# Two cross-attention layers on eight cores: first max row of each half issued by ScalarE, output rows in two parts, opening loads as steps of the list

## The chip, the cores and the metric

The kernel runs on the 8 cores of one Trainium2 chip. Each core works on 4 of the 32 batches, and no core waits for another. The metric is the device time in microseconds (us) of the slowest core; before the change the median of three runs is 302.35 us (302.13 to 303.14).

## What is computed

Two cross-attention layers, one behind the other, on `x` (32 batches of 112 rows by 320) with a context of 375 tokens by 512 for each batch. Both have 20 heads of 16 and share this form; the first one takes the first 77 tokens as text and 298 as image tokens, the second takes the last 8 as image tokens and 367 as text.

```python
q, k, v = heads(x @ Wq), heads(text @ Wk), heads(text @ Wv)
text_out = softmax(q @ k.T / 4) @ v
# layer 0: the image scores get a term that all heads share, and their result a factor for each row
sem = (softmax(x @ Wq @ (text @ Wk).T / 4) @ text) @ ip.T / 4
ip_out = side * (softmax(q @ k_ip.T / 4 + 0.5 * sem) @ v_ip)
# layer 1: the image scores get a mask made of boxes
ip_out = softmax(q @ k_ip.T / 4 + mask) @ v_ip
x = (text_out + ip_out) @ Wout + bout + x
```

## The kernel before, in words

**A list sets the order.** `ORDER` is a written list of steps such as `0.max.1.4` (batch, kind, layer, further numbers). Each engine walks the list and issues, in that order, its own part of each step; so one list fixes the order on TensorE (PE), VectorE (DVE), ScalarE (ACT), GpSimd (POOL) and of the transfers that SyncE (SP), POOL and ACT issue. `begin.` ahead of a step means that PE does the first half of its matmuls there, and the rest where the step itself stands. Steps of two batches are interleaved.

**Steps of a batch.** `ctx` splits the context into a high and a low part (three pieces), `weight.n` does so for one of eight weight matrices (batch 0 only: ACT casts the high part, line 532, DVE or POOL subtracts to get the low part, lines 718 and 951). Products of split operands have three terms for each block (line 1007). `kt`, `k.lay.m`, `v.lay.u`, `q.lay` are keys of text, keys, values and queries; `tp`, `tpn`, `tpT`, `gram`, `sem`, `semT` make the shared term of layer 0. `qs.lay.j` and `ks.lay.j` issue three transfers each (line 383), which stack high and low parts of queries or keys of a quarter of the heads in `q_st` and `k_st`. `max.lay.h` (line 1121) computes scores of a head to find each row's maximum on DVE (lines 794 to 799); `mT.lay.half` transposes the maxima of 12 or 8 heads, ACT copies them to `max_rows` (line 523), and `stack_max` issues two transfers (lines 403, rows for image and text) that put them into `q_st` as rows of their own, so that `exp.lay.g.c` (line 1137) gets scores with the maximum taken off. In layer 0 DVE adds the shared term (line 811) and ACT takes the exponential (line 603); in layer 1 ACT reads the scores itself (line 609). `pv.lay.g` multiplies by the values (line 1160), `oT` transposes the results back (line 1017), DVE divides and adds text and image parts (lines 823 to 842).

**Output.** `hsT.lay` transposes the 112 rows of `hs` in three chunks of 128 columns, ACT copies all three at once to `rowT` (line 549), `out.lay` is the product with `Wo` (three chunks, six matmuls), and DVE adds the residual (line 855). After layer 0, `xT.1` transposes the row again for `q.1`; after layer 1, `store` writes it out (line 621).

**Banks.** `Ring` deals PSUM banks in the order of the list: three in front (`kt`, `k`, `v.0`, `q.0`, `gram`, `tp`, `sem`, `exp` and so on), three at the back (`max`, `mT`, `oT`, `hsT`, `out`, `xT`, `q.1`). A step waits until the step that had its bank before has been read.

**Opening.** Sixteen halves of weights (`load_weight(n)`, line 431) go through seven staging places, four in `prob`, three in `wo`; half n, from 7 on, waits until n - 6 halves have been split. SP issues in a fixed order: context of batch 0, halves 0 to 3, `consts` (line 437), 4, 5, `x` (line 424), `Wq` of layer 0 (line 441), halves 6 to 11; halves 12 to 15 are `load` steps of the list. Both `Wo` go into the staging places once all weights are split (`wo`, line 492). `next` loads context and `x` of the next batch (lines 421, 424). `weight_lo_done` counts DVE's splits.

```python
def load_weight(n):
    if n >= STAGES:
        sp.wait_ge(weight_lo_done, n - STAGES + 1)
...
elif kind == "mT":
    for n in range(2):
        if MAX_ROWS_BY[n] == "SP":
            stack_max(sp, b, *step[1:], n)
```

Steps named in this text, as they stand in the list before: `0.q.0 0.v.0.0 0.gram.0 0.v.0.1 ... 0.tp.0`; on POOL `0.ks.0.2 ... 0.weight.5 ... 0.ks.0.3`; on SP `0.ks.1.0 0.ks.1.1 0.wo.0 0.ks.1.2`, and `1.mT.0.0 1.ks.1.0 1.masked 1.mT.0.1 1.ks.1.1 1.ks.1.2 1.ks.1.3 2.next`. The functions that the change touches, and those that call them:

Of the kernel before, what the change touches and what calls it, by code (L numbers as in the profile page):

```python
# [51 lines left out]
0.ctx.0.0 0.ctx.0.1 0.qs.0.0 0.weight.0 0.ctx.0.2 0.warm.0 0.ks.0.0 0.weight.1 0.kt.0 0.weight.2 0.k.0.0 0.k.0.1 0.weight.3  # L52
0.k.0.2 0.weight.4 0.q.0 0.v.0.0 0.gram.0 0.v.0.1 0.tp.0 0.tpn.0 0.begin.v.0.2 0.tpT.0 0.v.0.2 0.sem.0 0.semT.0 0.max.0.0
0.load.15 0.max.0.1 0.max.0.8 0.ks.0.1 0.max.0.9 0.max.0.2 0.ks.0.2 0.max.0.3 0.weight.5 0.max.0.10 0.begin.k.1.0 0.qs.0.1
0.max.0.11 0.max.0.4 0.load.13 0.begin.v.0.3 0.max.0.5 0.ones.0 0.qs.0.2 0.qs.0.3 0.v.0.3 0.load.12 0.max.0.6 0.load.14
0.max.0.7 0.max.0.16 0.ks.0.3 0.k.1.0 0.mT.0.0 0.weight.6 0.max.0.17 0.begin.k.1.1 0.max.0.18 0.max.0.19 0.max.0.12 0.k.1.1
0.max.0.13 0.weight.7 0.begin.v.1.0 1.next 0.max.0.14 0.max.0.15 0.v.1.0 0.begin.v.1.1 0.mT.0.1 0.ip.1 0.masks.0 0.v.1.1
0.v.1.2 0.ipk.1 0.mask.1 0.residual.0 0.exp.0.0.0 0.exp.0.0.1 0.exp.0.0.2 0.exp.0.1.0 0.ks.1.0 0.exp.0.1.1 0.exp.0.1.2
0.ks.1.1 0.exp.0.2.0 0.pv.0.0 0.exp.0.2.1 0.exp.0.2.2 0.pv.0.1 0.exp.0.3.0 0.exp.0.3.1 0.ipkT.1 0.wo.0 0.exp.0.3.2 0.pv.0.2
0.exp.0.4.0 0.exp.0.4.1 0.exp.0.4.2 0.ks.1.2 1.ctx.0.0 0.pv.0.3 1.ctx.0.1 0.ks.1.3 0.pv.0.4 0.oT.0.0 0.wq.1 0.extra 0.oT.0.1  # L60
0.oT.0.2 0.kip 1.ctx.0.2 0.masked 1.kt.0 0.ipv.1 0.hsT.0 1.qs.0.0 0.qs.1.0 0.qs.1.1 1.v.0.0 0.out.0 1.q.0 0.xT.1 1.k.0.0
0.q.1 1.k.0.1 1.k.0.2 0.qs.1.2 1.v.0.1 0.max.1.0 0.max.1.8 1.tp.0 1.begin.v.0.2 0.max.1.2 0.max.1.10 1.tpn.0 1.v.0.2
0.qs.1.3 0.max.1.4 1.gram.0 1.ks.0.0 0.max.1.6 0.max.1.16 1.qs.0.1 1.ks.0.1 1.begin.v.0.3 0.max.1.18 1.qs.0.2 1.v.0.3
0.max.1.12 1.tpT.0 0.mT.1.0 0.max.1.14 1.sem.0 1.begin.k.1.0 0.mT.1.1 1.max.0.0 1.max.0.1 1.k.1.0 1.max.0.8 1.begin.k.1.1
1.max.0.9 1.k.1.1 1.max.0.2 0.exp.1.0.0 0.exp.1.0.1 1.max.0.3 0.exp.1.0.2 0.exp.1.1.0 1.max.0.10 1.ks.0.2 0.exp.1.1.1
1.max.0.11 0.exp.1.1.2 1.max.0.4 0.pv.1.0 0.exp.1.2.0 1.max.0.5 1.max.0.6 0.exp.1.2.1 1.max.0.7 1.semT.0 0.exp.1.2.2
1.qs.0.3 1.max.0.16 0.pv.1.1 1.max.0.17 0.exp.1.3.0 1.max.0.18 0.exp.1.3.1 0.exp.1.3.2 1.max.0.19 0.pv.1.2 1.mT.0.0 1.ks.1.0
1.max.0.12 1.masked 0.exp.1.4.0 0.exp.1.4.1 1.max.0.13 0.exp.1.4.2 1.max.0.14 1.max.0.15 0.pv.1.3 0.pv.1.4 1.mT.0.1 0.oT.1.0
1.exp.0.0.0 0.oT.1.1 1.exp.0.0.1 1.ks.1.1 1.exp.0.0.2 1.v.1.0 1.exp.0.1.0 1.exp.0.1.1 1.exp.0.1.2 0.oT.1.2 1.begin.v.1.1
1.exp.0.2.0 1.ks.0.3 1.pv.0.0 1.ks.1.2 1.pv.0.1 1.exp.0.2.1 1.ks.1.3 1.exp.0.2.2 1.exp.0.3.0 1.v.1.1 0.hsT.1 1.exp.0.3.1  # L70
1.exp.0.3.2 1.exp.0.4.0 1.pv.0.2 1.exp.0.4.1 1.exp.0.4.2 0.out.1 1.pv.0.3 1.pv.0.4 1.oT.0.0 0.store.1 1.oT.0.1 1.residual.0
1.oT.0.2 2.q.0 1.kip 2.next 1.hsT.0 1.v.1.2 2.qs.0.0 2.qs.0.1 2.ctx.0.0 2.ctx.0.1 1.out.0 2.ctx.0.2 2.kt.0 1.xT.1 2.k.0.0
1.qs.1.0 1.qs.1.1 1.q.1 2.k.0.1 2.k.0.2 2.v.0.0 2.ks.0.0 2.tp.0 1.extra 1.max.1.0 1.max.1.8 2.gram.0 1.max.1.2 2.begin.v.0.1
2.tpn.0 1.max.1.10 2.v.0.1 1.max.1.4 2.tpT.0 1.max.1.6 2.begin.v.0.2 1.max.1.16 1.qs.1.2 2.qs.0.2 2.sem.0 1.max.1.18
1.mT.1.0 2.v.0.2 1.max.1.12 1.max.1.14 2.begin.k.1.0 2.k.1.0 1.mT.1.1 2.max.0.0 2.max.0.1 1.qs.1.3 2.begin.k.1.1 2.qs.0.3
2.max.0.8 2.ks.0.1 2.k.1.1 2.max.0.9 1.exp.1.0.0 2.begin.v.0.3 2.max.0.2 2.v.0.3 2.max.0.3 1.exp.1.0.1 2.max.0.10 2.semT.0
1.exp.1.0.2 2.max.0.11 1.exp.1.1.0 3.next 2.max.0.4 2.max.0.5 2.ks.0.2 1.exp.1.1.1 1.exp.1.1.2 2.ks.0.3 2.max.0.6 1.pv.1.0
1.exp.1.2.0 2.max.0.7 2.max.0.16 1.exp.1.2.1 1.exp.1.2.2 2.max.0.17 1.pv.1.1 2.mT.0.0 1.exp.1.3.0 1.exp.1.3.1 2.max.0.18
2.max.0.19 1.exp.1.3.2 2.max.0.12 1.pv.1.2 2.max.0.13 2.kip 1.exp.1.4.0 1.exp.1.4.1 1.exp.1.4.2 2.max.0.14 2.max.0.15
1.pv.1.3 1.pv.1.4 2.exp.0.0.0 2.mT.0.1 2.exp.0.0.1 1.oT.1.0 2.exp.0.0.2 2.exp.0.1.0 1.oT.1.1 2.ks.1.0 2.v.1.0 2.exp.0.1.1  # L80
2.ks.1.1 2.exp.0.1.2 1.oT.1.2 2.exp.0.2.0 2.ks.1.2 2.exp.0.2.1 2.pv.0.0 3.qs.0.0 2.extra 2.ks.1.3 2.pv.0.1 2.begin.v.1.1
1.hsT.1 2.exp.0.2.2 2.exp.0.3.0 2.exp.0.3.1 2.v.1.1 1.out.1 3.qs.0.1 1.store.1 2.masked 2.exp.0.3.2 2.exp.0.4.0 2.pv.0.2
2.residual.0 2.exp.0.4.1 2.exp.0.4.2 2.v.1.2 2.pv.0.3 3.ctx.0.0 2.qs.1.0 2.pv.0.4 2.oT.0.0 2.oT.0.1 2.oT.0.2 3.q.0 2.qs.1.1
3.ctx.0.1 2.fill.1.303 2.hsT.0 2.qs.1.2 3.ctx.0.2 3.kt.0 2.out.0 2.fill.2.304 2.xT.1 3.k.0.0 2.q.1 3.k.0.1 3.k.0.2 3.v.0.0
2.max.1.0 2.max.1.8 3.gram.0 2.max.1.2 2.max.1.10 3.tp.0 2.max.1.4 3.tpn.0 3.begin.v.0.1 2.max.1.6 2.max.1.16 3.qs.0.2
3.v.0.1 2.max.1.18 2.qs.1.3 2.mT.1.0 3.tpT.0 2.max.1.12 3.sem.0 2.max.1.14 3.begin.k.1.0 2.mT.1.1 3.ks.0.0 3.max.0.0
3.ks.0.1 3.max.0.1 3.max.0.8 3.max.0.9 3.k.1.0 3.max.0.2 3.ks.0.2 3.qs.0.3 3.begin.v.0.2 3.max.0.3 3.max.0.10 3.begin.k.1.1
3.max.0.11 3.semT.0 3.max.0.4 3.max.0.5 3.v.0.2 3.max.0.6 3.max.0.7 3.k.1.1 2.fill.1.305 3.residual.0 3.mT.0.0 3.max.0.16
3.max.0.17 3.max.0.18 3.begin.v.0.3 3.ks.0.3 3.max.0.19 3.max.0.12 3.max.0.13 3.v.0.3 3.exp.0.0.0 3.kip 3.exp.0.0.1
3.max.0.14 3.max.0.15 3.exp.0.0.2 2.fill.10.90 3.mT.0.1 3.ks.1.0 3.exp.0.1.0 3.exp.0.1.1 3.exp.0.1.2 3.pv.0.0 3.exp.0.2.0  # L90
3.exp.0.2.1 3.exp.0.2.2 3.pv.0.1 3.ks.1.1 3.exp.0.3.0 3.exp.0.3.1 3.exp.0.3.2 3.pv.0.2 3.exp.0.4.0 3.exp.0.4.1 3.exp.0.4.2
3.pv.0.3 3.pv.0.4 3.oT.0.0 2.exp.1.0.0 3.oT.0.1 2.exp.1.0.1 3.oT.0.2 3.begin.v.1.0 3.hsT.0 2.exp.1.0.2 3.extra 3.masked
2.exp.1.1.0 3.out.0 3.xT.1 2.fill.1.313 2.exp.1.1.1 3.q.1 3.ks.1.2 3.v.1.0 2.exp.1.1.2 2.pv.1.0 3.ks.1.3 3.begin.v.1.1
3.v.1.1 3.v.1.2 2.exp.1.2.0 3.max.1.0 3.qs.1.0 3.max.1.8 2.pv.1.1 3.max.1.2 3.qs.1.1 3.qs.1.2 3.max.1.10 2.exp.1.2.1
3.max.1.4 2.exp.1.2.2 2.exp.1.3.0 3.max.1.6 2.pv.1.2 3.mT.1.0 2.exp.1.3.1 2.exp.1.3.2 3.max.1.16 3.max.1.18 2.exp.1.4.0
2.exp.1.4.1 2.pv.1.3 2.exp.1.4.2 3.max.1.12 3.max.1.14 3.exp.1.0.0 2.pv.1.4 3.exp.1.0.1 2.oT.1.0 3.mT.1.1 3.exp.1.0.2
3.exp.1.1.0 3.exp.1.1.1 2.oT.1.1 2.oT.1.2 3.exp.1.1.2 3.pv.1.0 3.exp.1.2.0 3.exp.1.2.1 3.qs.1.3 3.exp.1.2.2 3.pv.1.1
3.exp.1.3.0 3.exp.1.3.1 3.exp.1.3.2 3.pv.1.2 3.exp.1.4.0 3.exp.1.4.1 3.exp.1.4.2 2.hsT.1 3.pv.1.3 3.pv.1.4 3.oT.1.0 3.oT.1.1
3.oT.1.2 2.out.1 3.hsT.1 2.store.1 3.store.1 3.out.1 2.fill.7.324
# [1267 lines left out]
```

## Time and profile before

| | |
|---|---|
| three runs, median | 302.35 us (302.13 to 303.14) |
| profiled execution | 301.1 us |
| its span (slowest core, core 3) | 299.3 us |
| spans of the eight cores | 294.3 to 299.3 us |
| PE busy in the span | 277.2 us |
| DVE, ACT, POOL busy | 186.4, 137.8, 61.1 us |

The span runs from the first to the last instruction of a core; the time of the execution has a little more around it. An engine's busy time says how full it is, not whether it is waited for: that is told by the chain of work that ended last, by the lists of waits, and by the timeline, whose rows give the start and the length of an instruction or a merged group, and in brackets the idle time ahead of it with what ended that.

### The profile page before, as it was taken

To read this page: it belongs to the slowest core of one execution; us is meant where nothing else is said; L and a number is where in the kernel's file an instruction comes from. 1 tells how busy PE (TensorE), PEld (TensorE's weight loads), DVE (VectorE), ACT (ScalarE), POOL (GpSimd) and SP (SyncE) were. 2 spreads that over 40 slices of the span, in tenths; PEclk is the share of its full clock that TensorE was granted. 3 is DMA by queue.
4 is the path that set the end of the run, shared out by engine and by line. 5 is a ranking of instruction groups with operands and counts; after the bars stand their busy time and mean duration, and the time that the engine had idled before them with its cause. 6 is when DMAs were issued, how large, how long until landed. Compare 5 with 4: busy or idle time off the path is not lost.

```text
span 299.3 us, 7260 instructions; the slowest of 8 cores (294.3 to 299.3 us)
## 1 busy us (share of the span) xinstructions
PE 277.2 (93%) x2842; PEld 243.5 (81%) x2842; DVE 186.4 (62%) x573; ACT 137.8 (46%) x311; POOL 61.1 (20%) x109
## 2 busy tenths in 40 slices
...
DMA packets 22052, 32.10 MB, mean 107 GB/s; under 512 B 5596, under 2 KB 17338, under 8 KB 22011
## 3 DMA queue, kind: packets, MB, share of 16 engines
...
q10 hardware_dynamic: 1024, 1.15, 1.3%
q8 instruction: 23, 0.38, 0.5%
...
## 4 chain that ended last, share of the span: by engine, by line
PE 72%; DVE 9%; DMA 5%; SPq 5%; ACT 5%; issue 2%; POOL 1%; DVEq 0%; POOLq 0%
PE ring_banks L1007 42%; PE outputs_pair L1160 8%; PE ring_banks L1121 6%; PE ring_banks L1137 6%; PE ring_banks L1017 4%; DVE row_max L794 3%; SPq L383 3%; ACT prob L603 3%; DMA ctx_in<-in_ctxT_dram 2%; DMA xT_in<-in_xT_dram 2%; DVE prob L811 2%; PE ring_banks L1268 2%; PE outputs_pair L1121 1%; DMA k_st<-k_lo 1%; POOL w_lo L951 1%
## 5 line engine op out<-in xcount | busy, mean ns | idle before, releaser
L1007 PE MATMUL ring_banks<-w_hi,ctx_hi 128*125 128x320 f32 (+1 forms) x128 | 42.4, 331 | 5.0 <-issue 5.0
L1137 PE MATMUL ring_banks<-q_st,k_st 103*125 103x224 f32 x240 | 42.3, 291 | 2.0 <-DMA q_st<-max_rows 0.9
L1121 PE MATMUL ring_banks<-k_st,q_st 96*112 96x376 f32 (+1 forms) x130 | 38.1, 357 | 3.8 <-DMA q_st<-q_lo 1.8
L811 DVE TENSOR_TENSOR prob<-ring_banks,semT 125x448 f32<-125x448 f32 x60 | 34.2, 618 | 9.9 <-PE ring_banks L1137 8.5
L1007 PE MATMUL ring_banks<-w_lo,ctx_hi 128*125 128x320 f32 (+1 forms) x128 | 40.3, 315 | 0.0
L1007 PE MATMUL ring_banks<-w_hi,ctx_lo 128*125 128x320 f32 (+1 forms) x128 | 40.1, 313 | 0.0
L1137 PEld LDWEIGHTS ring_banks<-q_st,k_st 103*125 103x125 f32 x240 | 33.3, 188 | 7.8 <-issue 3.5
L1160 PE MATMUL outputs_pair<-prob,val 125*17 125x112 f32 x1280 | 37.3, 260 | 2.2 <-ACT prob L603 1.9
L603 ACT ACTIVATE prob<-prob 125x448 f32<-125x448 f32 x60 | 32.8, 577 | 12.2 <-DVE prob L811 12.2
L799 DVE CUSTOM_DVE_ANT_0 ring_banks<-ring_banks,sem_f 112x298 f32<-112x298 f32 x80 | 37.3, 466 | 0.0
L1160 PEld LDWEIGHTS outputs_pair<-prob,val 125*17 125x17 f32 x1280 | 28.5, 97 | 8.3 <-ACT prob L603 3.9
L383 POOL DMA_DIRECT2D q_st<-q_hi x16 | 8.8, 555 | 125.4 <-ACT q_hi L523 124.5
L609 ACT ACTIVATE prob<-ring_banks 125x448 f32<-125x448 f32 x60 | 29.5, 545 | 5.9 <-PE ring_banks L1137 5.5
L794 DVE TENSOR_REDUCE row_max<-ring_banks 112x2 f32<-112x734 f32 x25 | 22.9, 918 | 10.9 <-PE ring_banks L1121 10.7
L1007 PEld LDWEIGHTS ring_banks<-w_hi,ctx_hi 128*125 128x125 f32 (+1 forms) x128 | 23.8, 186 | 7.2 <-issue 6.1
L1121 PEld LDWEIGHTS ring_banks<-k_st,q_st 96*112 96x112 f32 (+1 forms) x130 | 20.7, 177 | 9.3 <-issue 4.3
L1007 PE MATMUL ring_banks<-ctx_hi,w_hi 128*128 128x298 f32 (+2 forms) x80 | 27.0, 337 | 0.0
L1007 PE MATMUL ring_banks<-ctx_lo,w_hi 128*128 128x298 f32 (+2 forms) x80 | 25.9, 323 | 0.0
L1007 PE MATMUL ring_banks<-ctx_hi,w_lo 128*128 128x298 f32 (+2 forms) x80 | 25.9, 323 | 0.0
L798 DVE TENSOR_REDUCE row_max<-ring_banks 112x1 f32<-112x77 f32 x80 | 18.6, 233 | 10.6 <-PE ring_banks L1121 10.4
L1007 PEld LDWEIGHTS ring_banks<-w_lo,ctx_hi 128*125 128x125 f32 (+1 forms) x128 | 23.9, 187 | 0.1
L1007 PEld LDWEIGHTS ring_banks<-w_hi,ctx_lo 128*125 128x125 f32 (+1 forms) x128 | 23.7, 185 | 0.1
(145 smaller groups left out, 478.7 us busy)
## 6 DMA issues: line engine op xcount, KB each, us to landing
...
```

Of the source, the lines that this page charges most:

```text
L383: queue.dma_start(words(st)[32 * third:32 * third + 32, j:PAIRS:QUADS, :], part[32 * quad:32 * quad + 32, 0:n, :])\
L603: nc.scalar.activation(dst, dst, ACT.Exp).then_inc(prob_done, 1)
L609: nc.scalar.activation(dst, bank(b, "exp", 1, g, c)[0:CT, 0:GROUP_W], ACT.Exp).then_inc(free(b, "exp", 1, g, c), 1)
L794: nc.vector.tensor_reduce(row_max[:, text:text + 2], t[0:S, :, IP1:T], AX_X, ALU.max)
L798: nc.vector.tensor_reduce(row_max[:, text:text + 1], t[0:S, IP0:T], AX_X, ALU.max)
L799: nc.vector.tensor_tensor_reduce(t[0:S, 0:IP0], t[0:S, 0:IP0], sem_f[:, 0:IP0], 1.0, LEAST, ALU.add, ALU.max, row_max[:, image:image + 1]) ...
L811: nc.vector.tensor_tensor(prob[0:CT, n % 2, c * GROUP_W:(c + 1) * GROUP_W].rearrange("p (h s) -> p h s", h=4), bank(b, "exp", 0, g, c)[0:C ...
L1007: last = nc.tensor.matmul(dst, *terms[t], start=(t == 0), stop=(t == n - 1))
L1017: last = nc.tensor.transpose(dst, src, identf[0:n, 0:n])
L1121: last = nc.tensor.matmul(t[0:S, 0:TP], q_st[place][0:rows, p, r * S:r * S + S], k_st[place][0:rows, p, :], start=True, stop=True)
L1137: last = nc.tensor.matmul(t[0:CT, r * PAIR_W:r * PAIR_W + PAIR_W], k_st[place][0:K_EXP, p, c * CT:c * CT + CT], q_st[place][0:K_EXP, p, :] ...
L1160: last = nc.tensor.matmul(pv[n % 2][32 * j:32 * j + PV_W, a * S:a * S + S], val[0:CT, place_of(b, lay), u, h * PV_W:h * PV_W + PV_W], prob ...
```

## The change

Four edits and a new list. The first of the two max rows is issued by ACT, right behind its own copy. `hsT` becomes two steps, chunks 0 and 1 (heads 0 to 15) and chunk 2 (heads 16 to 19); DVE adds text and image parts of the first 256 columns behind `oT.1` and of the last 64 behind `oT.2`; `out` gets a `begin.out` with the first four of its six matmuls. The fixed block of opening loads goes, and `load.n`, `consts`, `x`, `wq.0` become steps of the list. The list is laid out anew.

```diff
-MAX_ROWS_BY = ("SP", "SP")
+MAX_ROWS_BY = ("ACT", "SP")
...
+            if step[:2] == ("begin", "out"):
+                step = step[1:]
+            if step[0] in self.NO_BANK or (b,) + step in self.slot:
                 continue
...
+        def chunks_of(step):
+            return ((0, KC - 1), (KC - 1, KC))[step[2]] if step[0] == "hsT" else (0, KC)
...
             load(0)
-            for n in range(0, 4):
-                load_weight(n)
-            sp.dma_start(consts[:, :], c_const).then_inc(const_loaded, 16)
-            for n in range(4, 6):
-                load_weight(n)
-            load_x(0)
-            sp.dma_start(wq[:, 0], Wq[0]).then_inc(wq_loaded[0], 16)
-            for n in range(6, len(LOADS) - 4):
-                load_weight(n)
...
+                first, end = chunks_of(step)
                 act.wait_ge(*filled(b, *step))
-                copy(rowT[:, :, :], bank(b, *step)[:, 0:KC * S].rearrange("p (k s) -> p k s", k=KC)).then_inc(free(b, *step), 1)
+                copy(rowT[:, first:end, :], bank(b, *step)[:, first * S:end * S].rearrange("p (k s) -> p k s", k=end - first))\
+                    .then_inc(free(b, *step), 1)
...
-                if n == 2:
+                if n > 0:
                     dve.wait_ge(*freed(b, *step))
-                    for part, dst in zip(hs2, (hs[:, 0:MOST * DH], hs[:, MOST * DH:C])):
-                        last = nc.vector.tensor_tensor(dst, dst, part, ALU.add)
-                    last.then_inc(hs_done, 1)
+                    dst = (hs[:, 0:MOST * DH], hs[:, MOST * DH:C])[n - 1]
+                    nc.vector.tensor_tensor(dst, dst, hs2[n - 1], ALU.add).then_inc(hs_done, 1)
...
-            def output(b, lay):
-                evacuated(b, "hsT", lay)
+            def output(b, lay, half):
+                evacuated(b, "hsT", lay, half)
+                if half == 0:
+                    if b == 0:
+                        pe.wait_ge(wo_loaded[lay], 16)
+                    claim(b, "out", lay)
+                t = bank(b, "out", lay)
+                for k in range(*chunks_of(("hsT", lay, half))):
+                    last = nc.tensor.matmul(t[0:S, 0:C], rowT[:, k, :], wo[:, lay, k, :], start=(k == 0), stop=(k == KC - 1))
+                if half == 1:
+                    last.then_inc(full(b, "out", lay), 1)
```

The new list where it matters below. SP's opening, each entry as it follows on that queue: `load.1 load.2 consts load.0 load.5 load.3 load.8 load.4 x load.6 load.7 wq.0 load.9 qs.0.0 qs.0.1 load.10 qs.0.2 qs.0.3 load.11 load.12 load.13 load.14 mT.0.0 load.15 mT.0.1`. Further stretches of it:

```
... 0.v.0.0 0.q.0 0.gram.0 0.ks.0.2 0.v.0.1 0.tp.0 0.begin.v.0.2 ... 0.sem.0 0.max.0.0 0.max.0.1 ... 0.semT.0 0.max.0.2 0.weight.5 ... 0.v.0.3 ... 0.k.1.0
... 0.ks.1.0 ... 0.ks.1.1 ... 0.ks.1.2 ... 0.wo.0 0.ks.1.3 ...
... 1.q.0 0.masked 1.qs.0.2 0.begin.out.0 0.out.0 ... 0.q.1 1.k.0.2 0.qs.1.0 1.v.0.0 1.tp.0 0.max.1.0 ...
... 2.next 0.pv.1.0 ... 1.mT.0.0 ... 1.ks.1.0 ... 1.mT.0.1 ...
... 3.oT.0.0 3.oT.0.1 3.begin.v.1.0 2.exp.1.0.0 3.oT.0.2 2.exp.1.0.1 3.hsT.0.0 3.hsT.0.1 3.begin.out.0 3.ks.1.2 3.out.0 ...
3.oT.1.2 2.begin.out.1 2.out.1 3.hsT.1.0 2.store.1 3.hsT.1.1 3.store.1 3.begin.out.1 3.out.1 2.fill.7.324
```

## Rows read from the trace of the kernel before

**Rows 1.** The page, parts 1 and 4: busy time by engine; shares of the last chain.

```profile
PE 277.2 (93%) x2842; PEld 243.5 (81%) x2842; DVE 186.4 (62%) x573; ACT 137.8 (46%) x311; POOL 61.1 (20%) x109
...
PE 72%; DVE 9%; DMA 5%; SPq 5%; ACT 5%; issue 2%; POOL 1%; DVEq 0%; POOLq 0%
```

**Rows 2.** Stretches, columns PE, PEld, DVE, ACT, POOL busy (instructions), clock, DMA share, GB/s.

```profile
136.00:216.00 80.00, 79.94 (x814) 73.79 (x813) 49.40 (x145) 38.64 (x89) 12.05 (x24) 1.00 0.37 91
```

**Rows 3.** Waits of PE: waited for what, us in total, times, longest us.

```profile
PE ring_banks L1121 <- DMA q_st<-q_lo: 1.8, 1, 1.8
PE ring_banks L1137 <- DMA q_st<-max_rows: 0.9, 1, 0.9
PE ring_banks L1007 <- DMA xT_in<-in_xT_dram: 0.9, 1, 0.9
```

**Rows 4.** Stretches, PE alone: length, PE busy (instructions), granted clock, DMA share, GB/s.

```profile
34.70:38.50 3.80, 1.52 (x7) 1.00 1.05 230
...
39.10:42.70 3.60, 3.60 (x14) 0.53 0.88 231
```

**Rows 5.** Timeline of the opening: first and fourth of ACT's casts, DVE's first splits.

```profile
8.40 0.72 ACT L532 CAST w_hi<-prob 128x640 fp32r<-128x640 f32 x1 [0.36 <-DMA prob<-in_w_k_text_dram]
...
10.82 1.55 DVE L718 TENSOR_TENSOR w_lo<-prob,w_hi 128x640 fp32r<-128x640 f32 x2
...
11.68 0.72 ACT L532 CAST w_hi<-prob 128x640 fp32r<-128x640 f32 x1 [0.22 <-DMA prob<-in_w_k_ip_dram]
```

**Rows 6.** Tile ctx_in between 48 and 54 us: its one load, issue to landing.

```profile
DMA to landing us min/median/max: 4.3/4.3/4.3
```

**Rows 7.** Line 431, the weight halves, first 40 us: issue to landing.

```profile
DMA to landing us min/median/max: 6.4/9.1/14.4
```

**Rows 8.** Timeline: DVE's last part of q.0, PE's first matmul of v.0.1.

```profile
27.79 0.50 DVE L777 SCALAR_TENSOR_TENSOR q_all_lo<-ring_banks,q_all_hi 128x336 fp32r<-128x336 f32 x1
...
28.39 0.38 PE L1007 MATMUL ring_banks<-w_hi,ctx_hi 128*125 128x320 f32 x1 [1.54 <-issue]
```

**Rows 9.** Timelines of SP, POOL and PE around the first maxima.

```profile
28.32 0.83 SPq L383 DMA_DIRECT2D q_st<-q_lo  x1
...
38.17 1.55 POOL L951 TENSOR_TENSOR w_lo<-wo,w_hi 128x640 fp32r<-128x640 f32 x1
...
38.51 0.73 PE L1121 MATMUL ring_banks<-k_st,q_st 96*112 96x376 f32 x3 [1.76 <-DMA q_st<-q_lo]
```

**Rows 10.** Tile max_rows: its transfers' issue, ns min/median/max; chain: second load of batch 2.

```profile
L403 SPq DMA_DIRECT2D q_st<-max_rows x32: 636/737/900, 47.0 to 282.6; - x32
...
128.93 0.53 SPq L421
```

**Rows 11.** Timeline of the end: ACT's issue of a store.

```profile
294.22 0.33 ACTq L621 DMA_DIRECT2D out_dram<-x_mid  x1
```

**Rows 12.** Timeline: both loads of Wo on SP, first output step on PE.

```profile
70.09 1.15 SPq L492 DMA_DIRECT2D wo<-in_Wo_dram  x2
...
75.80 1.78 PE L1007 MATMUL ring_banks<-wo,rowT 128*112 128x320 f32 x6
```

**Rows 13.** Tile in_Wo_dram: issue to landing of the two loads.

```profile
DMA to landing us min/median/max: 4.6/5.6/6.6
```

**Rows 14.** Timeline of PE: starts of tp.0 and its successor, of 1.k.0.1 and its successor.

```profile
30.22 0.20 PE L1007 MATMUL ring_banks<-k_hi,q_all_hi 128*112 128x78 f32 x1
...
31.04 0.39 PE L1007 MATMUL ring_banks<-w_hi,ctx_hi 128*125 128x320 f32 x1
...
83.45 0.39 PE L1007 MATMUL ring_banks<-ctx_hi,w_hi 128*128 128x298 f32 x1
...
85.22 0.42 PE L1007 MATMUL ring_banks<-ctx_hi,w_hi 128*128 128x376 f32 x1
```

**Rows 15.** Timeline of PE: transposes of the output rows and the output product, batch 3.

```profile
256.02 0.51 PE L1017 MATMUL ring_banks<-consts,hs 112*128 112x112 f32 x3 [0.68 <-DVE hs L842]
...
257.06 1.87 PE L1007 MATMUL ring_banks<-wo,rowT 128*112 128x320 f32 x6
```

More of the change, by code:

```diff
@@ L51 @@
 ORDER = """
[L52 to L99, printed above, removed]
+0.ctx.0.0 0.ctx.0.1 0.weight.0 0.ctx.0.2 0.warm.0 0.weight.1 0.kt.0 0.load.1 0.weight.2 0.load.2 0.consts 0.load.0 0.ks.0.0
@@ new lines @@
+0.weight.7 0.max.0.13 0.max.0.14 0.begin.v.1.0 0.max.0.15 0.v.1.0 0.begin.v.1.1 0.load.15 0.mT.0.1 0.ip.1 0.masks.0 1.next
+0.v.1.1 0.v.1.2 0.wq.1 0.ipk.1 0.mask.1 0.exp.0.0.0 0.ks.1.0 0.exp.0.0.1 0.exp.0.0.2 0.exp.0.1.0 0.ks.1.1 0.exp.0.1.1
+0.exp.0.1.2 0.residual.0 0.exp.0.2.0 0.ks.1.2 0.pv.0.0 0.exp.0.2.1 0.exp.0.2.2 0.pv.0.1 0.exp.0.3.0 0.exp.0.3.1 0.ipkT.1
+0.exp.0.3.2 0.pv.0.2 0.wo.0 0.ks.1.3 0.exp.0.4.0 0.exp.0.4.1 0.exp.0.4.2 1.ctx.0.0 1.qs.0.0 0.pv.0.3 0.pv.0.4 0.extra
+1.qs.0.1 0.oT.0.0 0.oT.0.1 1.ctx.0.1 1.ctx.0.2 0.oT.0.2 1.kt.0 0.ipv.1 0.hsT.0.0 0.hsT.0.1 1.q.0 0.masked 1.qs.0.2
@@ new lines @@
+0.begin.out.1 1.exp.0.4.2 0.out.1 1.masked 1.pv.0.3 1.pv.0.4 1.oT.0.0 1.oT.0.1 2.qs.0.1 0.store.1 1.oT.0.2 1.residual.0
+2.q.0 1.kip 1.hsT.0.0 1.qs.1.0 1.v.1.2 1.qs.1.1 1.hsT.0.1 1.begin.out.0 2.ctx.0.0 2.ctx.0.1 2.qs.0.2 1.out.0 2.ctx.0.2
+2.kt.0 1.xT.1 2.k.0.0 1.q.1 2.k.0.1 2.k.0.2 2.v.0.0 1.max.1.0 1.max.1.8 2.begin.v.0.1 1.max.1.2 2.v.0.1 1.max.1.10 1.qs.1.2
+2.tp.0 1.max.1.4 2.begin.v.0.2 1.qs.1.3 1.max.1.6 1.max.1.16 2.gram.0 2.tpn.0 1.max.1.18 1.max.1.12 2.v.0.2 2.tpT.0
+1.max.1.14 2.begin.k.1.0 2.ks.0.0 2.ks.0.1 1.mT.1.0 3.next 2.k.1.0 2.sem.0 2.begin.k.1.1 1.mT.1.1 2.max.0.0 2.max.0.1
```

60 lines of the change are left out of this document (50 added, 10 removed).

## The prediction, made before the change was run

> **What bounds the kernel now.** I read the page's first and fourth part first. TensorE (PE) is busy 93% of the span and carries 72% of the chain that ended last; no other engine has more than 9% of it [rows 1]. Then the table by stretches: from 136 to 216 us PE is busy 79.94 of 80 us [rows 2]. There a change of order can only move matmuls about. What can be won lies where PE stands still, so I went on to the list of PE's waits: 1.8 us for the stacked query rows of the first maxima, 0.9 for max rows, 0.9 for the next batch's x [rows 3]. Last I looked for the granted clock, since a wait can cost twice: in 34.70 to 38.50 PE works 1.52 of 3.80 us, and from 39.10 to 42.70 the clock stands at 0.53, that is mostly at 1.2 instead of 2.4 GHz, with PE fully busy [rows 4]. The kernel is thus bound by PE's work plus some eight waits, half of them in the first 45 us.
>
> **The base.** The profiled execution took 301.1 us, 1.8 more than its span of 299.3; the median of the three runs is 302.35, so 1.25 is added to what the sum gives on the profiled execution.
>
> **Opening loads, the price.** ScalarE (ACT) casts half 0 of the first weight at 8.40 and the fourth half at 11.68, so the queue delivers a half every 1.09 us [rows 5]. In the new list load.0 stands fourth, behind load.1, load.2 and consts. As third half it would be there at 10.6; consts adds something between 0 and one such step of 1.09; I take 0.9, near the top, as the safer side. That makes 11.5. Then 0.72 for the cast and 1.55 for VectorE's (DVE's) two splits [rows 5] give 13.8, where the splits now end at 12.37: PE's first real step, kt, slips by 1.4; DVE's second split also stands behind ACT's second cast of 0.72, and I take 1.65. Worse, load.8 is issued ahead of load.4, x, load.6, load.7, wq.0 and load.9, and load.8 waits until both halves of the first weight are split. All of these leave SyncE (SP) only after 13.8; now they leave before 12.4. From then on the queue is empty: the 752 KB of the second context landed 4.3 us after their issue [rows 6], so load.8 and load.4 (640 KB) should land by 18; with cast and split the third key step can start near 20.6. That is another 0.25 over kt's slip, and the first value step, which needs load.6 and load.7, about 0.4 more. Sum: **+2.3**. The bounds: +0.7, if consts and the extra cast cost nothing and the later loads come in time; and +7.6, if these loads take the median of 9.1 us that the weight halves took in the run before [rows 7].
>
> **Opening, what is given back.** The bank of v.0.1 was q.0's until now: PE stands 1.54 before 28.39, and DVE's last part of q.0 ends at 28.29 [rows 8]. In the new list v.0.0 stands ahead of q.0, the banks are dealt in list order, and v.0.1 gets v.0.0's bank, read long before: **-1.54**. tp inherits q.0's bank, but comes a whole value step later. Next the stacking of queries: the third transfer of the first quarter is issued at 28.32 and further weight halves sit in the same queue between the quarters; the new list has one load (load.10) between them and the rest behind. PE's wait for q_st before 38.51 should go: **-1.76**, at the least 0. On GpSimd (POOL), ks.0.3 stood behind two splits of 1.55, the second at 38.17 [rows 9]; it now stands ahead of them. The wait it caused is a few tenths of a microsecond and I leave it at nothing. If PE no longer stands in 34.7 to 38.5, the low clock of 39.1 to 42.7 may not come. It cost 47% of 3.6 us [rows 4], 1.7; I count half, **-0.85**, since the maxima remain paced by DVE; the ends are 0 and -1.7. Loads 11 to 15 now come after the queries; ACT waits for load.11 before it reads v.0.3 and k.1.0. By the 4.3 us of [rows 6] it lands near 41, before PE has those steps ready; that cover is thin. Opening together: 2.3 - 1.54 - 1.76 - 0.85 = **-1.85**, between -4.3 and +6.1.
>
> **Max rows by ACT.** SP issued both rows one behind the other, 0.74 each at the median [rows 10], and at 118 PE waited 0.9 for the second [rows 3]. With the first row on ACT the second leaves about 0.7 earlier, and the new list has more PE work between 1.mT.0.0 and the scores: **-0.9** (ends 0 and -0.92). The page "DMA: Bandwidth & Descriptors" of the Trainium skill, section "Issuing engines are not separate DMA queues", states that issuing from several engines saves only the sequencer's time to issue; by that rule the gain here would be at most the issue of 0.74, and the sum 0.16 smaller. What ACT pays: an issue on ACT took 0.33 [rows 11], sixteen of them 5.3; most stand where PE or DVE sets the pace. I take **+0.3**, between 0 and 5.3. Queued behind each on ACT are exp steps and copies.
>
> **2.next moved forward.** SP issued one transfer of keys, masks and max rows behind the other before it came to the second load of batch 2 at 128.93 [rows 10]; PE then waited 0.9 for x [rows 3]. In the new list 2.next stands before 1.mT.0.0 and waits for nothing late: **-0.9** (ends 0 and -0.92). What is late next there is PE's own work.
>
> **wo and the second query.** wo.0 now has ks.1.2 ahead of it as well: three issues, by the 1.15 for two in [rows 12] some 1.8. wo was issued at 70.09, its first part lands at the earliest after 4.6 us [rows 13], at 74.7, and the output step began at 75.80 [rows 12]: 1.1 of room against 1.8, so **+0.7** (ends 0 and 1.8). Between 0.q.1 and 0.max.1.0 PE had k.0.1, k.0.2 and v.0.1; now it has k.0.2, v.0.0 and tp.0. k.0.1 lasted from 83.45 to 85.22, tp.0 from 30.22 to 31.04 [rows 14]. The cover shrinks by 1.77 - 0.82 = 0.95, and since no view shows slack in the way of the stacked queries, I count all of it: **+0.95** (ends 0 and 1.2).
>
> **Output in two parts.** In batch 3, PE waits 0.68 for DVE's last sum; the three transposes follow at 256.02, then one copy and, from 257.06, the output's 1.87 [rows 15]. DVE's work is the same, so the last sum ends as before; but two thirds of the product, 1.25, now run while the last copy goes on. From 256.1 on 0.1 + 1.25 + 0.62 give 258.05 against 258.93: **-0.85** (ends 0 and -1.3). The six other pairs have PE work around them: 0; each costs ACT a second copy, in PE's cover. At the very end 2.out.1 stands ahead of 3.hsT.1.0 on PE, and the store's issue of 0.33 [rows 11] lies between ACT's two copies, so I count -0.1 at most, and 0 at the least.
>
> **Sum:** -1.85 - 0.9 + 0.3 - 0.9 + 0.7 + 0.95 - 0.85 - 0.1 = -2.65. On the profiled execution 301.1 - 2.65 = 298.45; at the median 302.35 - 2.65 = **299.7 us**. Its own range: with the opening at its good end and a third of the three new costs (0.3, 0.7, 0.95) saved, -4.3 - 0.8 - 0.65 = -5.75, 296.6; with the opening at nothing, -0.8, 301.55.
>
> **Rivals.** *The parked queue (slower).* If the loads behind load.8 take the 9.1 us of [rows 7] instead of 4, the third key step slips by 7.6 in place of 2.3; the waits it replaces (1.54, 1.76 and all of the clock's 1.7) give back 5.0, so the opening costs 2.6, and the rest of the sum is -0.8: 302.35 + 1.8 = 304.15. For it: nothing is in flight while SP stands, and small transfers by POOL share the engines. Against it: 9.1 us was measured in a full queue, 4.3 in an empty one. It decides from a slip of about 5.8 on. *ACT pays (no change).* If the sixteen issues meet ACT where PE waits for exps, half of 5.3 is on the path: -2.65 + 2.35 = -0.3, 302.05. For it: in the first layer's scores ACT is the last link of the chain. Against: PE's waits for exps are a small part of its list. An opening that comes out even leaves -0.8 and 301.55; it is counted here too.
>
> **Numbers.** A measurement of this kernel can tell about 0.3%, 0.9 us, from no change. Forecast 0.60, no change 0.17 (both ways to it), slower 0.23, of which the parked queue 0.20. The range runs from 296.6, the low end of the forecast's own, to 304.2, just over the price of the parked queue: about a tenth is left out on either side.
>
> **What would show it.** Right: kt starts 1 to 2 us later than now, no wait before v.0.1, none for q_st near 38, the score step of the first group 1.5 to 3 us earlier than now, no clock under 0.9 near 40, no wait of PE for x of batch 2, new waits of half a microsecond or more at 0.out.0 and 0.max.1.0. Wrong: v.0.0 later than 26, a wait of PE for w_hi or x in the opening, exps late by ACT's issues.

## The result, and the profile after

The changed kernel took 308.52 us (median of four runs, 307.88 to 309.47) against 302.39 for the kernel before: a ratio of 1.0195 with an interval of 1.0154 to 1.0236. It is slower by about 6 us, where I forecast 2.65 less. The profiled execution took 307.88; its slowest core, core 1, spans 305.8.

PE's waits over the whole of that core, as in [rows 3] (waited for what, us in total, times, longest):

```profile
PE ring_banks L1012 <- issue: 6.1, 1, 6.1
PE ring_banks L1012 <- DVE w_lo L724: 5.2, 1, 5.2
...
PE ring_banks L1126 <- issue: 2.0, 2, 1.3
PE outputs_pair L1165 <- ACT prob L609: 1.9, 2, 1.1
PE ring_banks L1188 <- issue: 1.0, 1, 1.0
```

The waits of [rows 3] for max rows and for x are gone. Of the 1.8 for stacked queries 0.7 is left, now ahead of the first maximum: the smaller part of the 2.0 (the transfer lands at 42.90, PE starts at 42.99). In place of all these stands one of 5.2 for the low part of a weight, which is not in [rows 3] at all. The 6.1 is the wait for the first weight, ahead of kt; 1.0 is for wo, and 1.3 is ahead of `0.max.1.2`, the third maximum of layer 1. The timeline of PE gives their places:

```profile
21.30 0.23 PE L1048 MATMUL ring_banks<-consts,att 78*128 78x78 f32 x1
26.72 0.68 PE L1012 MATMUL ring_banks<-ctx_hi,w_hi 128*128 128x376 f32 x1 [5.18 <-DVE w_lo L724]
...
84.33 1.84 PE L1188 MATMUL ring_banks<-wo,rowT 128*112 128x320 f32 x6 [1.02 <-issue]
...
100.50 0.57 PE L1126 MATMUL ring_banks<-k_st,q_st 101*112 101x376 f32 x2 [1.26 <-issue]
```

26.72 is the third key step, and the weight half it lacks is half 4 (load.4). SP's timeline shows when the loads left, GpSimd's what it issued at the same time:

```profile
4.24 0.61 SPq L440 DMA_DIRECT2D prob<-in_w_k_ip_dram  x1
14.51 0.33 SPq L440 DMA_DIRECT2D prob<-in_w_v_text_dram  x1
14.88 0.43 SPq L440 DMA_DIRECT2D wo<-in_w_k_text_dram  x1
15.36 0.43 SPq L433 DMA_DIRECT2D xT_in<-in_xT_dram  x1
15.83 4.31 SPq L440 DMA_DIRECT2D wo<-in_w_v_ip_dram  x1
```

```profile
10.16 0.70 POOL L922 DMA_DIRECT2D val<-in_aux_dram  x1 [0.32 <-POOL ctx_hi L918]
...
14.51 1.22 POOL L930 DMA_DIRECT2D k_st<-val  x2
```

SP issues nothing between the row at 4.24 and the one at 14.51: it is parked at half 8. Half 4 leaves at 14.88, at the same moment as GpSimd's two copies of the auxiliary rows into the stacked keys. The issue at 15.83 itself takes 4.31, so that what stands behind it leaves late too (half 9 at 19.95 on the mean of the eight cores, against 16.82 in the run e14 below). Issue to landing, for issues between 13 and 22 us (KB each, median us):

```profile
wo<-in_w_k_text_dram SPq DMA_DIRECT2D x1, 320.0 KB, 9.4
wo<-in_w_v_ip_dram SPq DMA_DIRECT2D x1, 320.0 KB, 10.6
...
k_st<-val POOLq DMA_DIRECT2D x2, 102.8 KB, 9.7
```

I had counted with the 4.3 us of [rows 6]; half 4 took 9.4. The stretches, in the columns of [rows 2], show what that did to the DMA engines and to the clock:

```profile
14.50:21.50 7.00, 6.92 (x38) 6.60 (x38) 2.14 (x3) 0.69 (x2) 1.23 (x3) 0.76 0.70 120
21.50:26.70 5.20, 0.03 (x1) 0.00 (x0) 1.60 (x3) 2.31 (x5) 0.00 (x0) 0.81 1.00 287
26.70:33.00 6.30, 6.28 (x26) 6.14 (x27) 3.75 (x7) 2.96 (x5) 0.30 (x1) 0.62 0.16 61
```

From 14.5 to 21.5 only 120 GB/s come in, from 21.5 on 287. And once PE has stood still for those 5.2 us, it works at a granted clock of 0.62: mostly at 1.2 GHz, as in [rows 4], only longer.

Since one core is one draw, here are starts of the same steps on all eight cores of one profiled execution each, averaged (us; the mean core, below), and the mean over the cores of the clock granted from 9 to 50 us. The end is that of PE's last instruction.

```
                     before  after  e1     e2     e4     e14
kt                   11.38   13.45  11.06  13.37  13.66  13.63
third key step       17.91   24.47  17.75  24.13  20.94  21.87
first maximum        34.10   40.53  33.88  41.19  35.11  36.77
first scores         55.46   60.97  53.96  62.58  55.50  56.73
first output         74.57   81.20  73.67  81.62  76.44  77.01
scores of batch 1   117.15  123.04 115.79 123.64 118.41 118.44
scores of batch 3   237.50  242.51 235.18 244.10 237.82 238.05
end                 296.28  302.03 294.77 302.95 297.67 297.74
clock, 9 to 50 us     0.920   0.862  0.945  0.833  0.930  0.915
```

(e1, e2, e4 and e14 are experiments below.) The changed kernel is 6.56 behind at the third key step, 5.51 at the first scores and 5.75 at the end. The whole loss is made before 25 us, and what is won and lost from the first scores on comes out even, to 0.24.

### The profile page after: what moved, and what is told of

Read it like the earlier page. It is cut to its first block, busy times and chain, and to the rows that moved or that the text cites. A ratio compares the mean times of both kernels' runs of the same rounds, so it can differ in the third digit from the quotient of the medians.

```text
span 305.8 us, 7277 instructions; the slowest of 8 cores (300.0 to 305.8 us)
## 1 busy us (share of the span) xinstructions
PE 278.7 (91%) x2842; PEld 246.5 (81%) x2842; DVE 188.0 (61%) x573; ACT 137.4 (45%) x319; POOL 60.5 (20%) x109
## 4 chain that ended last, share of the span: by engine, by line
PE 73%; DVE 11%; DMA 6%; ACT 5%; issue 2%; ACTq 1%; SPq 1%; DVEq 0%
PE ring_banks L1012 36%; PE outputs_pair L1165 9%; PE ring_banks L1142 8%; PE ring_banks L1126 6%; PE ring_banks L1022 5%; PE ring_banks L1188 5%; DVE row_max L800 3%; DMA wo<-in_w_k_text_dram 3%; DMA prob<-in_w_k_text_dram 3%; ACT prob L609 3%; DVE ring_banks L805 2%; PE ring_banks L1279 1%; PE outputs_pair L1126 1%; DVE prob L817 1%; DVE w_lo L724 1%
## 5 line engine op out<-in xcount | busy, mean ns | idle before, releaser
L1142 PE MATMUL ring_banks<-q_st,k_st 103*125 103x224 f32 x240 | 43.7, 293 | 1.1 <-ACT prob L615 0.4
L1126 PE MATMUL ring_banks<-k_st,q_st 96*112 96x376 f32 (+1 forms) x130 | 39.1, 363 | 3.6 <-issue 2.0
L1142 PEld LDWEIGHTS ring_banks<-q_st,k_st 103*125 103x125 f32 x240 | 35.0, 188 | 6.4 <-issue 2.6
L1012 PE MATMUL ring_banks<-ctx_hi,w_hi 128*128 128x298 f32 (+2 forms) x80 | 28.1, 351 | 5.2 <-DVE w_lo L724 5.2
L1012 PE MATMUL ring_banks<-ctx_lo,w_hi 128*128 128x298 f32 (+2 forms) x80 | 26.6, 332 | 0.0
L1012 PE MATMUL ring_banks<-ctx_hi,w_lo 128*128 128x298 f32 (+2 forms) x80 | 26.6, 332 | 0.0
L772 DVE TENSOR_TENSOR k_lo<-ring_banks,k_hi 128x376 fp32r<-128x376 f32 (+1 forms) x20 | 10.8, 546 | 21.3 <-ACT k_hi L564 21.0
```

The costliest lines, as they stand in the source:

```text
L1012: last = nc.tensor.matmul(dst, *terms[t], start=(t == 0), stop=(t == n - 1))
L1126: last = nc.tensor.matmul(t[0:S, 0:TP], q_st[place][0:rows, p, r * S:r * S + S], k_st[place][0:rows, p, :], start=True, stop=True)
L1142: last = nc.tensor.matmul(t[0:CT, r * PAIR_W:r * PAIR_W + PAIR_W], k_st[place][0:K_EXP, p, c * CT:c * CT + CT], q_st[place][0:K_EXP, p, :] ...
```

## The experiments

The chips differ by up to 2 us in the time of the kernel before, so each run is given as a ratio to the runs of the kernel before on its own chip, with its 95% interval.

**The order of the loads, whole.** e1 is the changed kernel with the old order of opening loads; e2 is the kernel before with the new one.

```
new: 1 2 consts 0 5 3 8 4 x 6 7 wq.0 9, then 10 ... between the queries
old: 0 1 2 3 consts 4 5 x wq.0 6 7 8 9 10 11
```

(In e2 halves 10 and 11 follow right behind 9.)

> The changed kernel with the opening loads (halves 0 to 11, consts, x, first query weight) in the old order, everything else as changed. Theory 'loads': the whole loss is made by the order of the opening loads; it goes, and what is left is the rest of the change, -0.6 by the distance between the two traces after the first scores: 301 to 302 us, and the third key step starts at 19 as before. Rival 'rest of the list': the loss comes from the steps laid out anew, and the time stays at 306 or more.

> The kernel before with the opening loads 0 to 9, consts, x and first query weight in the new order, and nothing else changed. Theory 'loads': the kernel before loses 6 to 8 us, 308 to 310. Rival 'rest of the list': 302 to 304.5. Rival 'both together' (the new loads cost only because the new list wants k and v earlier): between, 304.5 to 307.

Measured: e1 0.996 (0.9928 to 0.9992), e2 1.0184 (1.0132 to 1.0236). The loads alone make the whole loss, in either list. What is left of the change without them gains 0.4%, and by the table all of that 1.5 us is there at the first scores.

**First half, or parked queue.** Both are the changed kernel with one part of the new order undone.

```
e3: 0 1 2 consts 5 3 8 4 x 6 7 wq.0 9   (half 0 first; half 8 still parks the rest)
e4: 1 2 consts 0 5 3 4 x 6 wq.0 7 8 9   (half 0 fourth; nothing early behind half 8)
```

> The changed kernel with half 0 issued first among the halves, so kt should start at 12.5 as before; half 8 still stands ahead of half 4, x and halves 6, 7, and parks the queue until half 0 and 1's splits, near 12.4 instead of 14.5. Theory 'parked': the loads behind still land some 9 us after their issue, half 4 near 22; the third key step starts near 24.5 instead of 26.7; 306 to 307 us. Rival 'late first half': the delay of kt is what counts, and 5 us or more come back, 303.5 or less.

> The changed kernel with half 8 behind half 4, x, half 6, the query weight and half 7, so that nothing that is needed early stands behind a wait; half 0 stays fourth, kt stays near 14.6. Theory 'parked': half 4 is issued near 5 and lands by 15, the third key step starts near 21 instead of 26.7, and 4.5 to 6 us come back: 302.5 to 304. Rival 'late first half': 306 or more.

Measured: e3 1.0081 (1.0044 to 1.0118), e4 1.0016 (0.9986 to 1.0046). Unparking brings back 1.8%, half 0 first 1.1%; together that is more than the loss, so they overlap. e3 fits neither of its theories: half 4 left at 11.6 on the mean core and took 4.5 us, but half 6 and the query weight, a microsecond or two behind it, took 8.6 and 13.2. An empty queue is thus not slow by itself; something that begins near 13 us makes it slow.

**What slows the parked loads.** GpSimd issues five transfers there: side column, boxes and image prompt (three, small), then the two copies into the stacked keys as soon as their source has landed. All three kernels keep the new order of loads.

```diff
 e5, ahead of the first of the five:
+            pool.wait_ge(weight_loaded[9], 16)
 e13: the three small ones moved behind the fourth quarter of the stacked keys
 e14, ahead of the two copies alone:
             pool.wait_ge(aux_loaded, 16)
+            pool.wait_ge(weight_loaded[4], 16)
```

> The changed kernel, loads in its new order, but GpSimd issues its small transfers (side column, boxes, image prompt, the two copies into the stacked keys) only once half 9, the last of the opening loads, has landed. Theory 'small transfers': they are what makes the parked loads take 9 to 10 us from issue to landing; without them half 4 lands near 18.5, 4 us after its issue, the third key step starts near 21 to 22 instead of 26.7, and 3.5 to 5.5 us come back: 303 to 305. Rival 'empty queue': loads issued into an empty queue take that long by themselves, half 4 lands near 23 to 24 again, and the time stays within 1 us of the changed kernel's 308.5.

> The changed kernel with its own order of loads; the side column, boxes and image prompt are issued behind the stacked keys, the two copies into the stacked keys stay where they are. If these three slow the parked loads, half 4 takes near 4 us instead of 8.3 on the mean core, the third key step starts near 20.5 instead of 24.5, and as nothing is delayed that the maxima need, 3 to 4 us come back: 304.5 to 305.5. If the two copies do it, half 4 takes 7 us or more and the time stays within 1 us of 308.5.

> The other half: side column, boxes and image prompt stay, and the two copies into the stacked keys wait for half 4 to have landed. If the copies slow the parked loads, half 4 takes near 4 to 5 us and the third key step starts near 20.5 to 21.5; the time falls to 304.5 to 306. If the three small ones do it, half 4 takes 7 us or more and the time stays within 1 us of 308.5 or grows.

Measured: e5 1.0199 (1.0135 to 1.0263), e13 1.0094 (1.0055 to 1.0134), e14 1.0011 (0.9973 to 1.0048). Half 4 took, from issue to landing on the mean core, 8.3 us in the changed kernel, 7.9 in e13, 5.4 in e14 and 3.7 in e5. So it is mostly the copies that slow it: holding them alone takes 2.9 of the 4.6 us off that holding all five takes off, moving the three small ones alone 0.4. One wait ahead of the copies takes 1.8% off the time, with the order of loads left as it was. Against e1 (0.996) e14 still pays for the late first half: kt stands at 13.63 in the table. e14's slowest core, core 6: half 4 in the landings, PE's waits from 9 to 60 us, and GpSimd's timeline.

```profile
wo<-in_w_k_text_dram SPq DMA_DIRECT2D x1, 320.0 KB, 6.2
```

```profile
PE ring_banks L1013 <- issue: 5.8, 1, 5.8
PE ring_banks L1013 <- DVE w_lo L724: 1.9, 1, 1.9
```

```profile
13.48 0.59 POOL L926 DMA_DIRECT2D prob<-in_ipT_dram  x1
21.53 1.22 POOL L931 DMA_DIRECT2D k_st<-val  x2 [7.46 <-DMA wo<-in_w_k_text_dram]
```

The 5.2 of the changed kernel have become 1.9; the wait for the first weight stays, as it must. e13 gained 1% by the ratio without half 4 landing in time; in the profiled executions its cores end only 0.33 earlier than the changed kernel's on average (301.70), so where that 1% lies is left open. In e5 the loads came in best of all and nothing was won: the five transfers now leave beside the stacked queries, which the first maximum needs. The third of these takes 7.3 us there, lands at 38.61, and PE starts at 38.70. e5's slowest core, half 4 (320 KB, 3.3 us) and PE's wait of 4.8 near 38:

```profile
wo<-in_w_k_text_dram SPq DMA_DIRECT2D x1, 320.0 KB, 3.3
```

```profile
33.24 0.67 PE L1262 MATMUL ring_banks<-gram,semT 77*112 77x298 f32 x2
38.70 0.63 PE L1127 MATMUL ring_banks<-k_st,q_st 96*112 96x376 f32 x1 [4.79 <-issue]
```

**Max rows.** e8 is e1 with both rows on SP, `MAX_ROWS_BY = ("SP", "SP")`.

> The changed kernel with the old order of loads and both max rows issued by SyncE again. By my sum ACT's first row was worth -0.9 (the wait of PE near 118) and cost +0.3: this run would be 0.6 us above the old loads alone, 301.8. Rival 'the row is hidden': the new list has more work ahead of the scores and the second row is in time anyway: 301.2 within 0.4. Rival 'ACT pays': taking sixteen issues off ACT gains 1 us or more: 300.2 or less.

Measured: 0.995 (0.9917 to 0.9983), the same as e1. PE's wait for max rows in e8's slowest core:

```profile
PE ring_banks L1141 <- DMA q_st<-max_rows: 0.5, 2, 0.3
```

The wait of 0.9 near 118 doesn't come back, though SP issues both rows: the new list, not ACT, removed it. The row is hidden, as the rival had it.

**The output in two parts.** e9 is e1 with each output in one part again; e15 is the kernel before with two parts in its own list.

```diff
 e9:  3.hsT.0.0 3.hsT.0.1 3.begin.out.0 3.ks.1.2 3.out.0
   -> 3.hsT.0 3.ks.1.2 3.out.0                       (so for each pair)
 e15: 3.hsT.0 ... 3.out.0
   -> 3.hsT.0.0 3.hsT.0.1 ... 3.begin.out.0 3.out.0  (so for each pair)
```

> The changed kernel with the old order of loads and each output (its transposes, copy and product) in one part again; the list is otherwise the changed one. By my term the two parts were worth 0.85 us in batch 3: this run takes 0.85 more than the old loads alone, 302.2, and the way from the last product of attention outputs (the third oT of batch 3, layer 0) to the second query of batch 3 grows from 5.1 to about 6 us. Rival 'given back': the way grows but the next maxima wait for the stacked queries anyway, and the time stays within 0.3.

> The kernel before with each output in two parts (both transposes at the old place, the product's first part directly ahead of its second), its own list, loads and max rows on SyncE. By my term 0.85 us is gained in batch 3 and nothing elsewhere: 301.6, and the way from the third oT of layer 0 in batch 3 to the second query shrinks from 6.5 to about 5.7. If the parts are worth 5 us by themselves: 298 or less. If they only fill gaps that the new list opened by moving cover away: 302.4 within 0.5, and no way between two steps changes by more than 0.5.

Measured: e9 1.0113 (1.0047 to 1.0178), e15 1.0019 (0.9987 to 1.005). On the mean core e9 loses 1.46 between the scores and the output of batch 1, 1.75 in batch 2, 1.80 between the third oT and the second query of batch 3 (5.09 to 6.89). I had expected 0.85 in all, with nothing in batches 1 and 2. In batch 3 on its slowest core, PE's timeline:

```profile
260.61 0.51 PE L1016 MATMUL ring_banks<-consts,hs 112*128 112x112 f32 x3 [1.14 <-DVE hs L841]
261.65 3.48 PE L1006 MATMUL ring_banks<-wo,rowT 128*112 128x320 f32 x6 [0.53 <-ACT rowT L548]
264.46 0.96 PE L1136 MATMUL ring_banks<-q_st,k_st 103*125 103x224 f32 x2
265.78 0.51 PE L1016 MATMUL ring_banks<-consts,ctx_in 112*128 112x112 f32 x3 [0.36 <-DVE ctx_in L854]
```

The 3.48 is at half the clock: from 261.6 to 265.2 that core is granted 0.53, while the same six matmuls take 1.85 in the changed kernel. Three of the eight cores are at the low clock there (0.62 to 0.66 granted around the output, 1.00 on the other five) and take 4.9 to 5.2 us from the output to the second query, the other five 3.6; so of the 1.80 on the mean core some 0.6 is the clock, and the rest the wait.

In the old list two parts gain nothing: that way shrinks by 0.41, and another way of e15 is longer by 1.25 (from `0.max.1.2` to the first max rows of layer 1 in batch 0). Its second transpose also takes a bank of its own at the back; what that does to the steps behind was not separated. As far as these two runs show, the edit has no price of its own. It is worth what the list leaves uncovered: nothing in the old list, and in the new one 1.5% (1.0113 against 0.996 for e1), some 4.6 us, which has taken other work out from between the transposes and the output.

**Taking the new waits out.** These start from the old loads (e1) and aim at a kernel faster than both.

```diff
 e6:  - 0.v.0.0 0.q.0 0.gram.0 0.ks.0.2 0.v.0.1
      + 0.q.0 0.v.0.0 0.v.0.1 0.gram.0 0.ks.0.2
 e7:  e6, 0.wo.0 ahead of 0.ks.1.0; 1.tpT.0 1.begin.v.0.2 ahead of 0.max.1.2
 e10: e6, 0.masked 1.qs.0.2 behind 0.qs.1.2
 e11: e6, GpSimd's side column, boxes, image prompt behind 0.ks.0.3
 e12: e10 and e11;  e16: e11, the two copies wait for half 8;  e17: e11 again
```

> The changed kernel with the old order of loads, and q.0 ahead of v.0.0 and gram.0 behind v.0.1 in batch 0. With the old loads alone PE stands 3.03 us before v.0.0 for the second half of its weight. If that wait is on the path, q.0's 2.2 us of work goes into it and 1.5 to 2.5 us come back: 299 to 300 us, against 301.2 for the old loads alone. Rival: the values and maxima behind are paced by later loads and by VectorE, and under 0.5 us comes back.

> As the run with q.0 first, with two new waits of the changed list taken out as well: wo is issued ahead of the first stacked keys of the second layer (nothing it waits for ends after 54 us), and the transposed text scores and the first part of v.0.2 stand between the first two maxima of layer 1 in batch 0. In the old loads' run PE stands 1.93 us before out.0 and 1.36 before max.1.2. Theory 'both waits are on the path': 2.3 to 3.3 us less than the run with q.0 first. Rival 'cover only': something else ends these stretches, and less than 1 us is gained.

> The run with q.0 first, and on SyncE the masks' row and the third quarter of batch 1's queries moved behind the first two transfers of batch 0's second layer, which the next maxima wait for. Theory 'SyncE's queue sets that wait': the first transfer for those maxima leaves about 1 to 1.5 us earlier, PE's wait of 1.1 to 1.6 before max.1.2 shrinks below 0.5, and 0.8 to 1.5 us come back against the run with q.0 first (mean core 295.5). Rival 'landing': the transfers collide with GpSimd's and the wait stays; within 0.3.

> The run with q.0 first, and three of GpSimd's small transfers (side column, boxes, image prompt, needed only past 45 us) moved behind its stacked keys, near 32 us; the two copies into the stacked keys stay. Theory 'small transfers slow the weights': halves 7 to 11, issued between 10 and 15, land in 5 to 8 us instead of 10 to 13, the waits left in the opening get shorter, and 0.5 to 1.5 us come back. Rival: the copies into the stacked keys alone do the slowing, or the opening is no longer bound by these halves; within 0.3.

> Both edits, the late queries behind and the small transfers behind the keys, on the run with q.0 first. They touch different stretches, so their gains should add: 298.5 to 300 us if both theories hold, 301.3 if neither does.

> The run with q.0 first and three small transfers behind the keys, and now the two copies into the stacked keys wait until half 8 has landed, near 22 instead of 17. If they slow halves 9 to 11 on the path, 0.5 to 1.5 us less than e11 (ratio to before 0.990). If the opening is paced by the queries and VectorE there, within 0.5 of e11. If the maxima now wait for the copies, 0.5 or more above it.

> The same kernel as e11_small_behind_keys: a ratio of 0.991 to 0.998 to the kernel before if its gain is real.

Measured:

```
e6   0.9958 (0.9918 to 0.9998)    e12  1.0065 (1.0022 to 1.0109)
e7   1.0004 (0.9972 to 1.0037)    e16  1.0058 (1.0023 to 1.0094)
e10  1.0115 (1.005 to 1.018)      e17  0.9906 (0.9867 to 0.9945)
e11  0.994 (0.9903 to 0.9978)
```

e6 is no faster than e1 by the ratios, although on the mean core its first scores start 1.95 earlier; the time is the slowest core's, and in its profiled execution that one is 5 us behind the other seven (last section). Its forecast of 1.5 to 2.5 us missed. e7 missed: the way to the first output got 1.09 shorter on the mean core, the wait for wo was gone, and the way from there to layer 1's first max rows 2.25 longer; why the queries' transfers landed later there was not settled. e10 missed: the masks' row is waited for by the first maximum of layer 1, and the edit puts six issues ahead of it. On its slowest core the row leaves SP at 88.58 and PE stands 5.18:

```profile
88.58 0.81 SPq L468 DMA_DIRECT2D q_st<-mask_rows  x1
```

```profile
92.84 0.62 PE L1125 MATMUL ring_banks<-k_st,q_st 101*112 101x376 f32 x1 [5.18 <-issue]
```

e12 carries the same wait. e11 is faster than both kernels, on two chips (e17 is the same kernel). That it is faster than e6 is not shown, as their intervals overlap. Its expectation named the wrong reason, though: halves 7 to 11 land no faster than in e6 (8.9 to 12.3 us on the mean core, 9.1 to 12.1 in e6); what is quicker are the first three transfers of stacked queries (4.1 us against 4.9). e16 shows the same from the other side: with the copies held until half 8 is there, halves 10 and 11 take 8.7 and 7.0 us in place of 12.3 and 11.6, but the stacked queries 6.5, and the first maximum starts 2.8 later. Whatever leaves beside those copies pays for them.

## Why the prediction was wrong, step by step

**The step that failed** is "From then on the queue is empty: ... so load.8 and load.4 (640 KB) should land by 18". On the mean core half 4 landed at 22.1, and v.0.0 began at 28.3, past the 26 that I had named as the sign of being wrong. Of the slip of 6.56 at the third key step, 2.07 is kt's (I had 1.65) and 4.49 the parked loads' (I had 0.25 at that step and 0.65 with the first value step; the 0.25 does not come out of my own numbers, as 20.6 is only 1.6 behind the 19.00 of core 3, less than kt's 1.65). I priced them by the one transfer that travelled alone [rows 6], and knew of the other rows [rows 7]. The point that I mentioned and did not follow was GpSimd's copies: they start when their source has landed. In the kernel before that source waits in a full queue (7.0 us, copies issued at 17.1 on the mean core); with SP parked it lands in 3.9 and the copies leave at 13.7, right behind the three small transfers and just as the parked loads leave. Emptying one queue sent the other ahead. The Trainium skill, "DMA: Bandwidth & Descriptors", section "Queues, rings and completion order", says that each DMA engine takes turns, packet by packet, between the queues that have work for it; the landings of half 4 with and without the copies beside it (8.3 and 5.4) agree with such sharing, while no row here tells whether the turns go by the packet.

**The slower rival** named POOL's transfers as a reason, and its slip (7.6) is close to the 7.7 between the two slowest cores (19.00 to 26.72). That the number fits is in part luck: its 9.1 us is how long the halves took in SP's own full queue, where half 4 now left into an empty queue, beside the copies; and on the mean core the slip is 6.56. Its price of 304.15 fell short by its other half: it let 5.0 come back in the opening, and on the mean core 1.05 did.

**What was to come back in the opening.** No wait stands ahead of v.0.1 any more, but from the third key step to the first maximum the mean core takes 16.06 instead of 16.19: the 1.54 is not seen. With the old loads (e1) v.0.0 waits 3.0 for its weight on the profiled core, since q.0 no longer stands ahead of it; with the new ones PE works there at the low clock. The stacked queries: from the first maximum to the one that opens the last third (0.max.0.12) 10.70 instead of 12.39, which is 1.69 of the 1.76; but 0.77 is lost again from there to the scores. The low clock: counted as -0.85, it went the other way, 0.92 to 0.86 over 41 us, by estimate some 2.4 us of full-speed work; and the stretch that was to go is still there on core 1 (0.50 from 45.2 to 48.3).

These terms were mis-sized too, and not by the copies. Without the price of the loads my sum comes to -4.95; e1, which pays none of that price, gains 0.4%, about 1.2 us. With the 2.3 that I had counted, the change would by that estimate have come out about 1 us slower, not 2.65 faster.

**The rest** I put at -0.8, and it is +0.24 from first scores to end (240.82 to 241.06), 0.0 in e1. Waits gone as foreseen: max rows (by the list, not by ACT) and x. ACT's issues cost nothing that e8 can tell. The rule of the Trainium skill, "DMA: Bandwidth & Descriptors", section "Issuing engines are not separate DMA queues", which left ACT no more than SP's issue time to save, agrees with this: with both rows on SP the waits for max rows sum to 0.5 in e8, less than one issue of 0.74 [rows 10]. wo: 0.98 on the mean core (from the last product with values to the first output, 7.71 to 8.69) for my 0.7. The thinner cover ahead of layer 1's maxima: a wait of 1.26 on core 1 for my 0.95, though before `0.max.1.2` and not before `0.max.1.0`. The output in two parts, batch 3, after (PE's timeline):

```profile
261.44 0.41 PE L1022 MATMUL ring_banks<-consts,hs 112*128 112x112 f32 x2
262.27 0.32 PE L1022 MATMUL ring_banks<-consts,hs 112*128 112x112 f32 x1 [0.42 <-DVE hs L848]
262.43 1.85 PE L1188 MATMUL ring_banks<-wo,rowT 128*112 128x320 f32 x6
```

Two transposes run ahead of DVE's last sum, and its wait is 0.42 in place of 0.68 [rows 15]. From the third oT to the second query the mean core takes 5.09 instead of 6.54, better than my 0.85; but from that query to the first transpose of layer 1's outputs it takes 31.23 instead of 29.82, and the gain is given back within the batch. It is the new list that loses there and not this edit: without the two parts (e9) that way takes 31.00, against 31.30 in e1.
